# A decoder layer on one core: routing of the first batch moved into cross-attention, with new setup waits, a new stage edge and split expert products

### Which function is being tuned?

```python
# x: (4, 512, 128), ctx_1024: (4, 154, 128)
x = layernorm(x + self_attn(x))            # 8 heads, 2 kv heads of 32 latents, causal
x = layernorm(x + cross(ctx_1024, x))      # below; x is the side of the queries
x = layernorm(x + ffn(x))                  # below

def cross(ctx, lat):                       # 16 heads of 64, 512 queries
    ctx, lat = layer_norm(ctx) * g_m + b_m, layer_norm(lat) * g_l + b_l
    q = lat @ Wq                           # (128, 1024)
    k, v = split(concat([ctx, lat], 1) @ Wkv)          # 666 keys
    return softmax(q k^T / 8) v @ Wout     # per head, then (1024, 128)

def ffn(x):                                # 2048 tokens, 8 experts, top 2, capacity 640
    top_v, top_i = top_k(x @ w_g, 2)
    probs = softmax over the two chosen
    rank = running count of the tokens of each expert, first choices first
    kept where rank < 640
    h = gelu(rows_of_expert @ c_fc[e])     # (640,128) @ (128,512)
    y = h @ c_proj[e]                      # (640,512) @ (512,128)
    return sum over the kept choices of prob * y
```

### Which lines change?

Setup gets a semaphore for each group of loads, makes the identity first, orders the loads anew, and turns and splits the first batch of x itself (class `Turned`). The self block no longer waits for its last stores; the loads of the cross block that read them do. Batch 0's routing becomes a class `Close` whose methods run in the last two cross steps; batch 1's projection follows at the end of that block, and the close block starts with batch 1. The experts' first product becomes three products of halves in fp32r (high and low parts of rows and weights), with the splitting on VectorE. The scratch of the close block lies in the buffers of the values' output.

```diff
-            sp.dma_start(wq[:], I["wq"]).then_inc(loaded_self, 16)
-            sp.dma_start(wku[:], I["wk_up"]).then_inc(loaded_self, 16)
-            sp.dma_start(wvu[:], I["wv_up"]).then_inc(loaded_self, 16)
-            sp.dma_start(wo[:], I["wo"].rearrange("(h p) n -> p h n", p=P)).then_inc(loaded_self, 16)
-            sp.dma_start(wkd[:], I["wk_down"]).then_inc(loaded_self, 16)
-            sp.dma_start(C["wvd"][:], I["wv_down"]).then_inc(loaded_self, 16)
+            sp.dma_start(wq[:], I["wq"]).then_inc(wq_in, 16)
+            sp.dma_start(wku[:], I["wk_up"]).then_inc(up_in, 16)
+            sp.dma_start(wvu[:], I["wv_up"]).then_inc(up_in, 16)
+            sp.dma_start(wkd[:], I["wk_down"]).then_inc(down_in, 16)
+            sp.dma_start(C["wvd"][:], I["wv_down"]).then_inc(down_in, 16)
+            sp.dma_start(wo[:], I["wo"].rearrange("(h p) n -> p h n", p=P)).then_inc(wo_in, 16)
...
-            pe.wait_ge(consts, 11)
-            pe.wait_ge(loaded_self, 16 * 6)
+            pe.wait_ge(consts, 2)
+            pe.wait_ge(wq_in, 16)
...
+            pe.wait_ge(up_in, 32)
             pe.transpose(pu[:, 0, :], wku[:], C["ident"][0:DL, 0:DL])
             pe.transpose(pu[:, 1, :], wvu[:], C["ident"][0:DL, 0:DL]).then_inc(turned, 1)
+            first.turn(pe, C["xs"], C["ident"])
             pe.wait_ge(copied, 3)
             for h in range(HS):
                 t = pe.matmul(pa[:, h, :], wqT[:, h, :], upT[:, 0, :], start=True, stop=True)
             t.then_inc(combined, 1)
+            pe.wait_ge(wo_in, 16)
...
+            first.low(dve)
+            dve.wait_ge(down_in, 32)
+            for c in range(4):
+                dve.wait_ge(down_high, 1 + c)
+                dve.tensor_tensor(C["wk_lo"][:, :, c * DL:(c + 1) * DL], wkd[:].rearrange("p (g l) -> p g l", l=DL),
+                                  f(C["wk_hi"][:, :, c * DL:(c + 1) * DL]), ALU.subtract).then_inc(low, 1)
...
+            act.wait_ge(down_in, 32)
+            for c in range(4):
+                act.activation(C["wk_hi"][:, :, c * DL:(c + 1) * DL],
+                               wkd[:].rearrange("p (g l) -> p g l", l=DL), ACT.Copy).then_inc(down_high, 1)
+            first.high(act)
...
+    def turn(self, pe, xs, ident, b=0):
+        pe.wait_ge(self.x_in, 16 * b + 16)
+        for t in range(NT):
+            last = pe.transpose(self.ps[:, t * P:(t + 1) * P], xs[:, t, :], ident[:])
+        self.turned.done(last)
+
+    def high(self, act, b=0):
+        self.turned.now(act, b, 1)
+        self.high_done.done(act.activation(self.hi[:], self.ps, ACT.Copy))
+
+    def low(self, dve, b=0):
+        self.high_done.now(dve, b, 1)
+        self.low_done.done(dve.tensor_tensor(self.lo[:], self.ps, f(self.hi[:]), ALU.subtract))
+        self.kept.done(dve.tensor_copy(self.xT[:], self.ps))
...
+    def project(self, pe, i, pairs=range(PAIRS)):
+
+        if 0 in pairs:
+            self.t1_done.before(pe, i, 1)
+        for s in pairs:
+            last = pe.matmul(self.out_ps, self.C["wout"][:, s, :], self.C["oall"][:, i * PAIRS + s, :],
+                             start=(s == 0), stop=(s == PAIRS - 1))
+        if PAIRS - 1 in pairs:
+            self.out_done.done(last)
...
+    def back(self, pe, i):
+        self.t1_done.now(pe, i, 1)
+        self.y_done.before(pe, i, 1)
+        for t in range(NT):
+            ins = pe.transpose(self.back_ps[:, t * P:(t + 1) * P], self.t1[:, t * P:(t + 1) * P], self.C["ident"][:])
+        self.back_done.done(ins)
+
+    def turn(self, pe, i):
+        self.x2_done.now(pe, i, NT)
+        self.x2T_done.before(pe, i, 1)
+        for t in range(NT):
+            ins = pe.transpose(self.turn_ps[:, t * P:(t + 1) * P], self.x2[:, t, :], self.C["ident"][:])
+        self.turned.done(ins)
...
+    def normalise(self, dve, i):
+        y, step = self.y, self.step
+        self.back_done.now(dve, i, 1)
+        self.y_done.done(dve.tensor_tensor(y, self.back_ps.rearrange("p (n d) -> p n d", n=NT), self.C["x1all"][:, i, :, :], ALU.add))
+        self.y_done.now(dve, i, 1)
+        rows = [y[:, t, :] for t in range(NT)]
+        self.norm.moments(dve, i, step, self.held, rows)
+        self.norm.roots(dve, i, step)
+        self.x2_kept.before(dve, i, 2 * NT)
+        self.norm.apply(dve, rows, [self.x2[:, t, :] for t in range(NT)], self.x2_done)
...
-
-            sp.wait_ge(stored, 16 * SETUP_STORES)
-            x1_kept.now(sp, B - 1, 16)
-            for k in range(VOUTS):
-                sp.wait_ge(v_kept[k], 16 * (len(range(k, B * FULL, VOUTS)) + (2 * B if k == n % VOUTS else 0)))
...
+                    if first:
+                        for k in range(VOUTS):
+                            sp.wait_ge(C["v_kept"][k], 16 * len(range(k, B * FULL, VOUTS)))
+                        sp.wait_ge(C["tail_kept"][0], 32)
                     for x in range(2):
                         sp.dma_start(v[x][:].rearrange("p k c -> p (k c)"),
                                      C["vals"].rearrange("b s p k c -> (b s) p (k c)")[bass.ds(j - 1 + x, 1)]
                                      .rearrange("s p c -> p (s c)")).then_inc(v_in[x], 16)
+                    if first:
+                        sp.wait_ge(C["tail_kept"][1], 32 * (B - 1))
+                        sp.wait_ge(C["x1_kept"], 16 * B)
...
                     max_scores(j + 1, o, 0)
                     max_scores(j + 1, o, 1)
+                else:
+                    K.back(pe, 0)
...
                 if left:
                     X.max_row(pe, C, j + 1)
+                else:
+                    K.turn(pe, 0)
                 if left > 1:
                     queries(j + 2, s, u + 1)
                     keys(j + 2, s)
+                elif left:
+                    pe.wait_ge(C["wout_in"], 16)
+                    norm.now(pe, PAIRS - 1, 1)
+                    maxed.now(pe, j + 1, 2 * NT)
+                    K.project(pe, 0)
                 values(j, s, u, range(3, FULL))
 
-            turns(pe, step)
-            pe.wait_ge(C["wout_in"], 16)
-            norm.now(pe, PAIRS - 1, 1)
-            for p in range(PAIRS):
-                if p == PAIRS // 2:
-                    den_out.before(pe, STEPS - 1, 1)
-                    denominators(STEPS - 1, 1)
-                last = pe.matmul(q_ps, C["wout"][:, p, :], C["oall"][:, p, :], start=(p == 0), stop=(p == PAIRS - 1))
-            last.then_inc(out0_done, 1)
+            turns(pe, step, step)
+            K.logits(pe, 0)
+            den_out.before(pe, STEPS - 1, 1)
+            denominators(STEPS - 1, 1)
+            K.lg_done.now(pe, 0, 1)
+            norm.now(pe, 2 * PAIRS - 1, 1)
+            K.project(pe, 1)
+            pe.wait_ge(K.cleared, 4)
+            K.places_of(pe, 0)
...
                 if left > 1:
                     X.high(act, j + 2, s)
+                elif left:
+                    K.spare_free(act)
+                    K.constants_act(act)
+                    K.projected(act, 0)
+                else:
+                    K.turned_out(act, 0)
+                    K.keep(act, 0, 0)
                 outputs(j, s)
 
-            turns(act, step)
+            turns(act, step, step)
+            K.logits_out(act, 0)
+            K.keep(act, 0, 1)
+            K.weights_exp(act, 0)
             den_copy(STEPS - 1)
-            act.wait_ge(out0_done, 1)
-            act.activation(C["t1"][:], q_ps, ACT.Copy).then_inc(t10_done, 1)
+            K.projected(act, 1)
+            K.carried(act, 0)
...
                 if left:
                     X.maxima(dve, j + 1)
+                else:
+                    dve.wait_ge(C["x1_kept"], 16 * B)
+                    K.spare_free(dve)
+                    K.normalise(dve, 0)
                 if not first:
                     reciprocals(j - 1)
                     normalise(j - 1, 1 - s, u if s else u - 1)
                 if left > 1:
                     X.low(dve, j + 2, s)
 
-            turns(dve, step)
+            turns(dve, step, step)
+            K.choose(dve, 0)
             reciprocals(STEPS - 1)
             normalise(STEPS - 1, 1, STEPS // 2 - 1)
+            K.place(dve, 0)
...
+            for i in range(1, B):
+                K.back(pe, i)
+                if i > 1:
+                    K.places_of(pe, i - 1)
+                if i + 1 < B:
+                    K.project(pe, i + 1, range(0, 6))
+                K.turn(pe, i)
+                if i + 1 < B:
+                    K.project(pe, i + 1, range(6, PAIRS))
+                K.logits(pe, i)
+            K.places_of(pe, B - 1)
...
                 pe.wait_ge(w_in[s], 32 * (i + 1))
-                xeT_done.now(pe, e, 2)
+                xe_low.now(pe, e, 2)
+                wf_low.now(pe, e, 1)
                 for c in range(FC):
                     act_done.now(pe, e, c - 1) if c >= 2 else act_done.before(pe, e, FC - 1 + c)
                     for k in range(2):
```

(228 more changed lines are left out.)

303 lines of the change are left out of this document (190 added, 113 removed).

### What did one profiled run look like?

One profiled execution on the slowest core, in us unless ns is written; L12 is line 12 of the kernel. 1 busy time (PEld: TensorE's weight loads), 2 busy tenths in 40 slices (PEclk: granted clock), 3 DMA queues, 4 the chain that ended last, 5 costly groups with the idle time before them and its releaser, 6 DMA issues. The chain is left out here.

```text
span 958.7 us, 16610 instructions
## 1 busy us (share of the span) xinstructions
PE 828.1 (86%) x5488; PEld 505.9 (53%) x5488; DVE 641.0 (67%) x1061; ACT 459.0 (48%) x638; POOL 521.2 (54%) x363
## 2 busy tenths in 40 slices
PE   3777898986699999999999999999999988159980
PEld 3545565654456555655565555555555435147860
DVE  1656878676468788878887888788878547412325
ACT  1453656563456555555555565556565513113321
POOL 4121222120087868686868787778777814725452
PEclk9978999998899999999999999999999999569995
DMA  6990122222701110111011001101110010114324
GB/s 207 250 207 17 44 87 75 57 71 77 210 7 56 55 37 18 55 55 32 23 55 55 21 33 55 55 20 35 55 55 9 25 44 26 53 45 131 99 68 131
DMA packets 78394, 64.89 MB, mean 68 GB/s; under 512 B 5138, under 2 KB 66506, under 8 KB 78232
## 3 DMA queue, kind: packets, MB, share of 16 engines
q1 hardware_dynamic: 72632, 57.28, 21.4%
q0 software_dynamic: 3040, 6.11, 2.0%
q10 hardware_dynamic: 2688, 1.05, 0.4%
HBM read 35.59 MB, written 28.33 MB: 67 GB/s over the span
## 5 line engine op out<-in xcount | busy, mean ns | idle before, releaser
L1224 POOL TENSOR_TENSOR psum<-psum,probsx 128x1024 f32<-128x1024 f32 (+1 forms) x128 | 313.5, 2449 | 11.1
L402 DVE TENSOR_REDUCE halves<-mx 128x2 f32<-128x668 f32 x256 | 212.5, 851 | 72.3 <-PE mx L368 69.0
L1354 ACT ACTIVATE probsx<-sc 128x1024 f32<-128x1024 f32 x192 | 196.1, 1025 | 64.7 <-PE sc L1279 55.4
L1299 PE MATMUL sc<-probsx,v 128*64 128x512 f32 x640 | 154.8, 605 | 2.1 <-ACT probsx L1354 1.1
L1224 POOL TENSOR_TENSOR psum<-probsx 128x1024 f32<-128x1024 f32 x32 | 76.7, 2397 | 111.0 <-ACT probsx L1354 111.0
L1392 DVE RECIPROCAL rdenx<-denx 128x512 f32<-128x512 f32 x32 | 107.3, 3353 | 28.5 <-ACT denx L1364 28.5
L516 POOL TENSOR_SCALAR_AFFINE_SELECT probs<-probs 128x256 f32<-128x256 f32 x64 | 25.5, 410 | 138.6 <-ACT probs L895 138.6
L368 PE MATMUL mx<-ks,qs 64*128 64x334 f32 x512 | 84.1, 342 | 7.4 <-ACTq L238 7.4
L1299 PEld LDWEIGHTS sc<-probsx,v 128*64 128x64 f32 x640 | 39.3, 136 | 95.0 <-issue 69.6
L1273 PE MATMUL sc<-qs,ks 64*128 64x512 f32 x384 | 86.2, 441 | 0.4 <-ACT probsx L1354 0.4
L1277 PE MATMUL sc<-qs,ks 64*128 64x512 f32 x384 | 77.0, 392 | 0.0
(11 more groups left out here) (238 smaller groups left out, 1449.4 us busy)
## 6 DMA issues: line engine op xcount, KB each, us to landing
v<-vals SPq DMA_DIRECT2D x32, 384.0 KB, 3.6
vals<-vout SPq DMA_DIRECT2D x20, 512.0 KB, 3.3
w<-wpair SPq DMA_DIRECT2D x30, 256.0 KB, 3.9
xslots<-empty SPq DMA_DIRECT2D x16, 325.0 KB, 10.3
xe<-xslots SPq DMA_DIRECT2D x8, 325.0 KB, 3.3
yrows<-zero SPq DMA_DIRECT2D x4, 512.0 KB, 5.7
vals<-zero SPq DMA_DIRECT2D x4, 512.0 KB, 6.7
wf<-in_L_ffn_c_fc SPq DMA_DIRECT2D x8, 256.0 KB, 3.7
```

The source lines that it names most:

```text
L402: self.maxed.done(dve.tensor_reduce(self.halves[:, k, t, :], self.mx[k][:, :, 0:HALF], AX_X, ALU.max, negate=True))
L1224: summed.done(pool.tensor_tensor(psum[s][rows, :, :], probs[rows, :, 0, :] if c == 1 else psum[s][rows, :, :], probs[rows, :, c, :], ALU.add))
L1299: last = pe.matmul(o_ps[head[h], :], v[s][:, c, head[h]], probs[:, h, c, :], start=(c == 0), stop=(c == FULL - 1))
L1354: expd.done(act.activation(probs[rows, :, c, :], sc[c % 2][rows, :, :], ACT.Exp, scale=CROSS_SCALE))
```

### How fast was the old version?

| what | us |
|---|---|
| three executions, median (lowest to highest) | 960.45 (960.02 to 961.88) |
| the profiled execution, its time and its span | 960.5, 958.7 |
| TensorE, VectorE, GpSimd, ScalarE busy | 828.1, 641.0, 521.2, 459.0 |
| first transposes of setup; first work of the self block | 10.41; 20.39 |
| last store of the self block issued; first matmul of the cross block | 254.18; 257.95 |
| first instruction of the close block | 778.08 |
| first scatter starts; last of 32 scatters ends | 801.83; 841.43 |
| first expert's first product; one expert, from the turn of its rows to the next | 849.87; about 10 |
| mean activation of an expert's block; copies of its turned rows | 0.70; 0.69 and 0.28 |

### What was expected?

Bounds: TensorE's load wait at the start, store waits at the self-cross edge, GpSimd's serial scatters after cross-attention. Sum: 960.5 - 6 (setup) - 5.5 (edge) - 0.5 (routing) + 5 (experts) = 953.5 us, range 945 to 960.

### Did it help?

The kernel now needs 1.5% more time.

The changed kernel takes 975.95 us (974.76 to 976.97, four executions) against 960.86 us before in the same rounds: ratio 1.015, 95% interval 1.013 to 1.0171, so 15 us slower. The profiled execution has a span of 973.8 us (958.7 before).

What follows compares the result with a forecast made beforehand.

Steps and rivals of the forecast that it cites:

- Experts: Experts' stage: split products let 0.4 us per expert through, splitting holds TensorE 1.2 us per expert; net 5 us lost over eight.
- the term that the prediction did have: Experts: VectorE's splitting ahead of the scaled rows holds TensorE 1.2 us per expert.
- Early routing: Cross block to last scatter: block ends 11 us later, scatter stage shortens by 11 to 12 us; net about 0.5 gained.
- The prediction's other side: Whole kernel: start's saving lost to self stage's stores, cross block's end moves 16 us, experts lose; near 963 us; slower 0.10.
- Setup: Kernel start: a semaphore per load and the turn inside setup bring the keys some 6 us sooner.
- the edge: Between self- and cross-attention: moving the stores' waits behind the block's end removes 5.5 of 7.44 us of idling.

### Why was the prediction wrong?

The forecast was 953.5 us, in a range of 945 to 960, with a chance of 0.10 for slower; the kernel became slower, 975.95 us. **The main cause is the experts' stage: with the experts of before put back the changed kernel took 958.17 us, 17.8 us less.** Taken one after the other, setup and edge alone gave 949.90 - 960.66 = -10.8 us, the early routing on top +8.3, the split experts on top of both +17.8, in all +15.3.

- *Experts, forecast as 5 us lost net.* This step failed, by a missing term. The sum had the splitting (about 1.2 us of TensorE waiting per expert), but not the wait ahead of it: VectorE waits for the next expert's weights before it splits them, and it scales the rows of the expert in hand only behind that. Those weights are loaded when the expert before has been scaled. So a load of about 4 us stood in every turn of the ring, and VectorE waited 31.7 us for weights in six turns. With the first weights loaded one expert earlier, under a semaphore of their own, and all splitting kept the kernel took 965.79 us, 10.2 us less. What stayed, 7.6 us against the old experts, is the term that the prediction did have. Its own terms, 1.2 us lost and 0.4 us gained per expert, give 6.4 us for eight experts, not the 5 that it put down.

- *Early routing, forecast as 0.5 us gained net: the cross block ends 11 us later, and from there to the last scatter it takes 11 to 12 us less.* The second half held: from the end of the cross block to the end of the last scatter it took 64.9 us before (777.80 to 842.70) and 53.7 after (786.79 to 840.48). The first was mis-sized: measured from the denominators in the 31st of 32 cross steps, the block's end came 20.1 us later instead of 11 (49.6 us against 29.5). Most of the missing 9 us are VectorE's normalisation, put beside GpSimd's sums. It took 15.9 us there, and TensorE waited 4.14 us for its rows; with GpSimd's sums cut to 8 columns it took 5.5 us, the wait went, and the stretch took 39.5 us, 10.0 more than before and close to the forecast. The rest is TensorE's clock. It fell behind the wait to 0.50 (1.2 GHz) from 766 to 778 us, and the projection behind it took 9.13 us. In two runs with the same cross block, one with the experts of before and one with their first weights loaded early, the wait was 4.1 us too and the clock fell, but it was back at 1.00 (2.4 GHz) by 776 us: the projection took 7.13 us and the stretch 46.2 us. With the small sums it stayed at 1.00. So the normalisation beside the sums costs 6.7 us, and the last 3.4 us are how long the clock stayed low in the profiled execution; why that differs is not shown. The Trainium skill, page "SBUF — State Buffer", section "SBUF: two separate sides", says that a VectorE operation in a two-port mode, or one with two inputs in SBUF beside a GpSimd operation that reads SBUF, and the GpSimd operation exclude each other: the one that starts first holds a shared port pair for its whole instruction, and the other waits. The trace agrees: a 128x4 operation took 2.38 us beside a sum of 2.40 us, and 0.16 us between two. The prediction's other side, a kernel near 963 us, had this block end 16 us later, which is close to what was measured; but the gain at the start, which it gave up, was kept, and it had the same 5 us for the experts.

- *Setup, forecast as 6 us gained, and the edge, as 5.5.* The sum of 11.5 us was met by chance (the first cross product came 11.6 us earlier, the medians gave 10.8), but not the parts. Setup gave 8.2 us. At the edge, from the start of the self block's last activation to the first cross product it was 7.34 us before, 6.39 after, and 5.49 us with setup and edge alone: a gain of 1 to 2 us. The prediction took 5.5 of the 7.44 us for which TensorE idles there for a wait on stores. The sync queue still issues nine stores there, from 240.10 to 244.0 us, and the block ends only behind them; only the wait for their landing went (from the last issue's end to the next block 2.6 us before, 0.8 after). Another 2.5 us came inside the self block in this execution. That block took 227.62 us before, 225.15 in the changed kernel, and 225.98 to 227.75 in the four other runs with the same setup and self block, so this is scatter between executions. Why TensorE starts 0.9 us later behind the edge when the routing is in the cross block wasn't tried.

### What carries over to other kernels?

When an engine gets new work on an input that is loaded, look at what stands behind it in that engine's queue and at what starts the load: if the load waits for the work behind, the whole latency of the load enters the loop, and here a semaphore of its own and an earlier place for that load took 10.2 us out again. Before work is moved into a gap of one engine, look at which engine runs long SBUF operations at that moment; here VectorE's normalisation took 5.5 us with GpSimd nearly quiet and 15.9 us beside its sums. Price an edge between blocks by what is still issued in it, not by the idle time of one engine.

### What was not expected of the hardware?

- A VectorE operation of 128x4 elements took 2.38 us beside a GpSimd sum of 128x1024, and 0.16 to 0.19 us where no long sum ran. The same was in the profile before for `oall`: 1.23 us for a product of 128x512 beside the last step's sums (767.14; the sums ended at 770.58) and 0.69 us at the end (777.11), when GpSimd had finished. VectorE's reciprocal of 128x512 kept its 3.35 us beside the sums (738.96, while the sums ran from 736.23 to 746.34).
- Split fp32r products of 320 columns began 0.15 us apart at full clock (875.09, 875.24, 875.39; the first took 0.23) and 0.27 us at half clock (849.59, 849.85, 850.12), so three take 0.45 us, where a single product had taken 0.57 us at full clock (eight in 4.54 us, from 861.98). The faster products brought no gain in any run here: with the wait for weights taken out the kernel still took 7.6 us more than with the single products.
